# A 256 KB input load issued from ScalarE's queue as its first instruction, not as the third load of SyncE's queue

**Trace summary.** One profiled execution on the slowest core, in us unless ns is written; L12 is line 12 of the kernel. 1 busy time (PEld: TensorE's weight loads), 2 busy tenths in 40 slices (PEclk: granted clock), 3 DMA queues, 4 the chain that ended last, 5 costly groups with the idle time before them and its releaser, 6 DMA issues.

```text
span 53.9 us, 1235 instructions; the slowest of 8 cores (53.2 to 53.9 us)
## 1 busy us (share of the span) xinstructions
PE 47.5 (88%) x432; PEld 38.3 (71%) x432; DVE 26.7 (49%) x95; ACT 20.4 (38%) x58; POOL 19.7 (37%) x71
## 2 busy tenths in 40 slices
PE   2996499998999989999989899789999999999920
PEld 0354358787897968979365755189999999999910
DVE  2032537378837359710244391625836648437720
ACT  4511300179571453285230993016521430431300
POOL 4795703999100965486104001240594000000000
PEclk9999999999999999999999999999999999999999
DMA  0394998999989999999400000000000000000001
GB/s 0 81 138 142 248 301 285 295 288 303 331 273 329 305 313 309 232 280 271 135 5 0 0 0 0 0 0 0 0 0 0 0 18 0 0 0 0 0 0 49
DMA packets 5638, 6.65 MB, mean 123 GB/s; under 512 B 672, under 2 KB 3872, under 8 KB 5632
## 3 DMA queue, kind: packets, MB, share of 16 engines
q1 hardware_dynamic: 5632, 6.57, 43.6%
HBM read 6.50 MB, written 0.07 MB: 122 GB/s over the span
## 4 chain that ended last, share of the span: by engine, by line
PE 65%; DMA 9%; DVE 7%; ACT 5%; POOL 3%; issue 3%; SPq 1%; DVEq 0%; ACTq 0%
PE ps L704 16%; PE ps L719 10%; DMA ctxp<-in_ctx 9%; PE ps L400 4%; POOL rstd L285 3%; PE ps L630 3%; PE ps L678 3%; PE ps L606 2%; PE ps L499 2%; DVE mx L890 2%; PE ps L528 2%; PE ps L665 2%; PE ps L532 2%; PE ps L557 2%; PE ps L414 2%
## 5 line engine op out<-in xcount | busy, mean ns | idle before, releaser
L704 PE MATMUL ps<-XT,ew 128*128 128x128 f32 x76 | 9.7, 276 | 0.0
L704 PEld LDWEIGHTS ps<-XT,ew 128*128 128x128 f32 x76 | 9.0, 192 | 0.0
L719 PE MATMUL ps<-ew,am 128*128 128x128 f32 (+1 forms) x48 | 6.7, 278 | 0.0
L285 POOL TENSOR_TENSOR rstd<-sumsq,neghalf 128x1 f32<-128x1 f32 x5 | 2.8, 552 | 9.1 <-ACT square L755 8.7
L719 PEld LDWEIGHTS ps<-ew,am 128*128 128x128 f32 (+1 forms) x48 | 6.0, 191 | 0.1
L410 PE MATMUL ps<-zeros 128*128 128x512 bf16 x12 | 4.4, 506 | 1.0 <-DVE zeros L865 1.0
L1013 DVE TENSOR_TENSOR am<-ps,sg 128x384 f32<-128x384 f32 x4 | 2.2, 557 | 3.1 <-PE ps L704 2.9
L285 POOL TENSOR_TENSOR rstd<-mv,neghalf 128x1 f32<-128x1 f32 x5 | 2.7, 555 | 1.3 <-DVE mv L847 1.1
L410 PEld LDWEIGHTS ps<-zeros 128*128 128x128 bf16 x12 | 1.3, 123 | 2.6 <-issue 1.3
L863 DVE TENSOR_TENSOR YN<-ps,rstd 128x128 f32<-128x128 f32 x3 | 0.9, 291 | 4.5 <-POOL rstd L285 4.5
L1004 DVE SCALAR_TENSOR_TENSOR X<-ps,wexp,X 128x128 f32<-128x128 f32 x8 | 2.8, 345 | 0.7 <-PE ps L719 0.3
(11 more groups left out here) (222 smaller groups left out, 107.1 us busy)
## 6 DMA issues: line engine op xcount, KB each, us to landing
ew<-in_w SPq DMA_DIRECT2D x4, 384.0 KB, 7.6
ew<-in_w SPq DMA_DIRECT2D x4, 320.0 KB, 7.1
ew<-in_w SPq DMA_DIRECT2D x8, 128.0 KB, 5.6
mlp<-in_mlp SPq DMA_DIRECT2D x1, 521.0 KB, 7.2
qw<-in_qw SPq DMA_DIRECT2D x1, 384.0 KB, 5.5
ew<-in_w SPq DMA_DIRECT2D x8, 48.0 KB, 6.7
late<-in_late SPq DMA_DIRECT2D x1, 271.0 KB, 7.5
ctxp<-in_ctx SPq DMA_DIRECT2D x1, 256.0 KB, 5.1
```

What stands on the lines that cost most here:

```text
L285: return g.tensor_tensor(power(name)[0], src, exponent[:], ALU.pow)
L704: last = pe.matmul(dst, ew1[:, e // 2, at:at + 128], XT[:], start=True, stop=True)
L719: last = pe.matmul(ps[:, B_OE + e % 2, 0:D], am[0:kn_, e % 2, j, :], ew2[0:kn_, e, j, :], start=(i == 0), stop=(i == NCHUNK - 1))
```

**Timings so far.**

| what | value |
|---|---|
| median of 3 runs | 55.63 us (55.62 to 55.81) |
| the profiled execution, its own time | 55.63 us |
| its span, slowest of 8 cores (core 3) | 53.9 us |
| spans of the 8 cores | 53.2 to 53.9 us |
| granted TensorE clock, mean of each core | 0.994 to 1.000 of full speed |
| busy share of the span: PE, VectorE, ScalarE, GpSimd | 88%, 49%, 38%, 37% |
| share of the chain that ended last: PE, DMA, VectorE, ScalarE | 65%, 9%, 7%, 5% |

**Reference program.**

```python
def _L0_xattn_ref(kq, v, Wk, bk, Wq, bq, Wv, bv, W1, b1, W2, b2):
    k = (kq @ Wk + bk)...            # 16 heads of 8
    q = (kq @ Wq + bq)...
    vv = (v @ Wv + bv)...
    scores = einsum('bhqd,bhkd->bhqk', q, k) + _shifted_causal_mask(T)
    attn = softmax(scores)
    out = einsum('bhqk,bhkd->bhqd', attn, vv)...
    return gelu(out @ W1 + b1) @ W2 + b2
...
x = x + tanh(g_xattn[0]) * _L0_xattn_ref(_layernorm(x), ctx_1024, ...)
x = x + tanh(g_ffn[0])   * _L0_ffn_ref(_layernorm(x), ...)                 # 3 quantised blocks
x = x + tanh(g_xattn[1]) * _L1_xattn_ref(_layernorm(x), ctx_1024, ctx_1024, ...)  # linear attention
x = x + tanh(g_ffn[1])   * _L1_ffn_ref(_layernorm(x), ...)                 # 8 experts, top 2
```

**Modification.** The load of the context leaves SyncE's queue, where it stood third, and becomes the first instruction of ScalarE's stream. Size, source, destination and semaphore are the same. All of SyncE's later loads move up by one place.

```diff
         @block.sync
         def _(sp):
             sp.dma_start(X[:], x_in).then_inc(ld["x"], 16)
             sp.dma_start(first[:], first_in).then_inc(ld["first"], 16)
-            sp.dma_start(ctxp[:], ctx_in).then_inc(ld["ctx"], 16)
             sp.dma_start(qw[:], qw_in).then_inc(ld["q"], 16)
             sp.dma_start(sc[:], sc_in).then_inc(ld["q"], 16)
...
         def _(act):
             a = nc.scalar
 
+            act.dma_start(ctxp[:], ctx_in).then_inc(ld["ctx"], 16)
             act.wait_ge(ld["first"], 16)
             a.activation(tg[:], f("gates"), ACT.Tanh).then_inc(M["tanh_sb"], 1)
             act.wait_ge(F["x1T"], 1)
```

**After the run.** New time over old: 1.0354, so slower.

| what | before | after |
|---|---|---|
| median | 55.63 us (5 runs, 55.45 to 60.98) | 57.77 us (5 runs, 57.53 to 61.29) |
| ratio after/before, 95% interval | | 1.0354 (1.0306 to 1.0402), slower |
| mean start of VectorE's statistics of X, 8 cores | 2.95 us | 4.01 us |
| X, issue to landing, over the 8 cores | 1.9 to 2.5 us | 2.5 to 3.5 us |
| context, issue to landing, over the 8 cores | 4.1 to 5.1 us | 2.8 to 3.8 us |

What follows compares the result with a forecast made beforehand. The prediction took the context's arrival to bound the kernel where the change acts: 0.86 us gain less 0.55 us for X's delay leaves 0.31 us, from 55.63 to 55.3 us, range 54.75 to 55.9 us.

Steps and rivals of the forecast that it cites:

- that the context's arrival bounds the kernel: Start of the value products: they wait for the context until 6.86 us, could start at 6.00; gain at most 0.86 us.
- The size of X's delay: X's load, no longer alone on the DMA engines: delay taken as 0.55 us, off the gain one for one.
- the queues share by bytes: DMA engines, X beside the context: 64 KB of context slip in ahead of X's end, costing 0.33 us.
- the alternation by rows: DMA engines, X beside the context: nearly all 256 KB of context pass ahead of X's end, costing about 1.3 us.
- The sum for the bad case: Whole kernel, queues alternating row by row: X 1.3 us later, 56.1 us; chance of slower by over 0.5% was 0.16.
- The context's landing: Context load: issued at about 0.80 us, 0.9 us earlier, it would land at about 5.9 us.
- The small terms: ScalarE: issuing takes about 0.4 us of mere waiting for its first load; SyncE: later loads issued some 0.47 us earlier.
- That SyncE's later loads matter nowhere: SyncE's queue: later loads are each issued some 0.47 us earlier, with nothing critical seen there.

**Why the prediction was wrong.**

**The main cause.** The load moved to ScalarE's queue runs beside X, and X heads the critical chain. VectorE could start its statistics of X at a mean of 4.01 us instead of 2.95. With the context issued only after X had landed, the mean was 2.94 us again, so it is the company of the context that delays X; that the two take turns row by row on the DMA engines is inferred from the lengths of the delays below. TensorE's longer idle time ahead of the transposition then kept it at half speed for longer on some cores. With three more filler products (products on zeros that keep TensorE busy at the start) the ratio to the kernel before fell from 1.035 to 1.018 with X as late as ever: about one half of the loss is TensorE's speed, the other half the late X, with some part of the longer filler in it.

**The step that failed first: that the context's arrival bounds the kernel, so that up to 0.86 us are to be had.** It was read from the core of the profile's page, core 3, where the value products did wait from 5.99 to 6.86 us. On six of the other seven cores of the same profile they started right behind the query product, and on the seventh (core 6) 0.12 us after its end. Core 0 of the kernel before (start us, us, instruction):

```profile
6.07 0.39 PE L443 MATMUL ps<-XT,first 128*128 128x128 f32 x2
6.39 0.66 PE L447 MATMUL ps<-ctxp 128*64 128x128 f32 x8
```

Core 2 spanned 53.8 us against core 3's 53.9 us without waiting for the context. The metric is the slowest core, so in that execution removing one core's wait could bring about 0.1 us. In the kernel before, with the context's load split in SyncE's queue so that the half that the value products read landed earlier and nothing ran beside X, core 3 did not wait any more and the time changed by a factor of 0.9993 (0.9970 to 1.0016).

**The size of X's delay.** The prediction let it come off the gain one for one, and that held: the transposition starts 1.03 us later in the mean of the cores (4.84 us before, 5.87 us after). But it took 0.55 us for it, between 0.33 us (the queues share by bytes) and 1.3 us (they alternate row by row), and the delay was 1.05 us in the mean. The context in rows of 1 KB instead of 2 KB, the same 256 KB, brought the mean start of the statistics down to 3.54 us, a delay of 0.59 us; sharing by bytes would give the same 0.33 us in both. So the prediction's other case, the alternation by rows, is the one that fits the runs. The Trainium skill, page "DMA: Bandwidth & Descriptors", section "Queues, rings and completion order", says that each DMA engine goes round the queues that have work packet by packet, and calls 9 to 17 descriptors a typical packet. The changed kernel's profile counts 144 packets in ScalarE's queue for 128 rows, about one per row, and the measured count decides here; if it counts the page's packets, each of X's 0.5 KB rows let a 2 KB row pass, and the two delays agree with that.

**The sum for the bad case, 55.63 + 1.3 - 0.86 = 56.1 us.** The kernel took 57.77 us. Two things are wrong in it: the 0.86 us were not there to be taken, and nothing stands for what a late X does to TensorE, a term put at nothing without a reason. With what was measured it comes close: 55.63 + 1.05 for X is 56.68 us, and the filler's 1.7% of the time is another 0.96 us, 57.64 us in all (an estimate from these ratios). Before, TensorE's gap between the last filler and the transposition was at most 0.4 us (over the eight cores of the profile); after, it was 0.6 to 1.8 us. With the context in rows of 1 KB, the four cores that were still at half speed in the value products (1.12 us for them) ended at 55.4 to 55.8 us and the four others (0.66 us) at 53.4 to 54.0 us. The prediction treated TensorE's products as of fixed length, though the profile of before shows the same transposition at both speeds, on core 2 and on core 3:

```profile
4.69 0.42 PE L400 MATMUL ps<-ident,XN 128*128 128x128 f32 x1
```

```profile
4.62 0.30 PE L400 MATMUL ps<-ident,XN 128*128 128x128 f32 x1 [0.28 <-DVE XN L855]
```

**The context's landing, forecast at about 5.9 us.** It landed earlier, at 3.6 to 4.6 us (issued at 0.79 us, 2.8 to 3.8 us on its way), well before TensorE could use it. The prediction had left its time from issue to landing as it was. The wait was gone on every core, and that had no value on the cores that set the time.

**The small terms.** That the issue costs ScalarE 0.4 us in which it would only wait held: the table load moved from 0.79 to 1.22 us and ended ahead of the tanh's wait. That SyncE's later loads matter nowhere was shown for X only: with the context issued after X they were still as early as in the changed kernel, and X was on time.

**What to carry to other kernels.**

A second queue does not come for free: here it changed the order of service, and the small load with short rows that heads the critical chain lost 1.05 us to the long rows in the other queue. Before a wait is priced from the profile, look whether the cores that tie for the slowest have it too; here one of eight had it in the profiled execution. Where the start of a kernel warms TensorE with filler, whatever delays the first real product also needs the filler to be refitted, or the delay may be paid about twice, as here (1.05 us of delay, 2.1 us of time).

**What the runs showed of the hardware.**

- A load in a queue of its own can be served much later than in line. The 256 KB context took 4.1 to 5.1 us as third in SyncE's queue, 2.8 to 3.8 us when it started beside X, and 5.4 to 8.3 us when it was issued at 2.6 to 3.3 us beside a queue of 3 and 4 KB rows. Turns by rows would explain the direction; this was not tested.
- TensorE started at half speed in every run, the lower of its two levels (1.2 and 2.4 GHz). On core 3 of the kernel before, the first six filler products of 512 columns took 0.46 us each (2.74 us for the six), and five of the same shape later in the kernel, from 32.91 us on, 0.25 us each (1.26 us).
- The profile's granted clock says 1.00 over the slow six too, and over core 2's stretch to about 9 us after the change, where eight products took 1.12 us instead of 0.66. The durations tell the clock better than the clock column at the start of a kernel. The Trainium skill, page "TensorE: Matmul & The Clock Gate", section "What's actually happening", calls the half-rate state the default that activity releases; the filler's durations agree.
- With the context issued only after X had landed, TensorE waited 2.2 to 5.1 us for it ahead of the value products, and behind that wait the granted clock was 0.50 on all eight cores (12 to 15 us).
- In the profiled execution of the changed kernel, three cores that ran at full speed (0.30 us for the transposition) after an idle time of 1.4 to 1.8 us were put to a granted clock of 0.50 shortly after they had resumed work; core 3, idle for 1.3 us, was not. That it was this idle time that did it was not shown.
